# Value products of a chunk's last three key tiles issued together, in a causal attention and int8 layer on one core

## Chip, core and metric

The kernel runs on one core of a Trainium2 chip. The metric is the device time of one execution in microseconds, as a median of several runs. The profile is one further execution, taken by the hardware profiler.

## What is computed

Eight sequences of 1024 rows with 256 columns go through attention and an int8 product, each followed by a residual sum and a layer norm. The attention has 16 query heads on 4 key heads of width 16, a causal mask, and a position factor on queries and keys:

```python
xn = x * rsqrt(mean(x * x) + EPS) * norm_w
q, k = (xn @ w_q) * rf, (xn @ w_k) * rf        # 16 and 4 heads of 16
scores = einsum('brknd,bkmd->brknm', q5, k) / scale
p = softmax(where(causal, scores, -inf))
s = einsum('brknm,bkmd->brknd', p, v)
x = layernorm(x + (x + s @ w_o))
x = layernorm(x + ffn(x))                      # ffn: one scale for all x, int8 product, bias
```

## The kernel before

The batches of one sequence each run one after the other, as a software pipeline that is written out by hand for each engine. Engines meet by semaphores only, and each engine's queue is worked off in program order.

A batch has four units, each with four query heads that share the four key heads. A unit is two chunks of 512 queries. Chunk 0 has four key tiles of 128, chunk 1 has eight, so a unit has 12 steps (a chunk and a key tile) and a batch 48. The last four key tiles of each chunk lie on the diagonal: their steps cover 512, 384, 256 and 128 columns. For a step, TensorE makes four transposed scores (`scores_t`, line 721), one for each key head, into a ring of three PSUM banks. ScalarE takes the exponential of each into the tile `prob` (`exp`, line 916). GpSimd zeroes what lies above the diagonal (`mask`, line 1395). TensorE multiplies with the values (`times_v`, line 739): four heads, in column groups of 32, in float32, which the profile shows as eight matmuls in two passes of four. All steps of a chunk add up in one bank, `ps_o`. ScalarE copies that bank to `o_sb` after the chunk (`read_output`, line 926).

TensorE's order within a step `n` has four slots. Slot `h` issues score `h` of step `n + 1`. Slot 1 also issues the value product of step `n - 1`. Each slot then issues its share of `bank` matmuls (line 707), which make plain scores ahead of time, from which VectorE takes row maxima (lines 1099, 1103) for a later unit. Four banks of a second ring hold them. Projections and other jobs stand at the end of fixed steps (`JOBS`): the query projections of the next batch at steps 22, 23, 25 and 27, the output projection at 4, 6, 12 and 14.

The maxima go into the scores as three further rows of the queries. When the last maximum of the next unit is there, in the ninth step of a unit, GpSimd splits it into three bfloat16 parts (lines 1347 to 1353), TensorE transposes them (line 684, job "max"), ScalarE copies them two steps later (`max_rows`, line 887), and SyncE moves them with three transfers into the query tiles (`load_max`, line 534). The first score of a unit waits for these transfers:

```python
                if n % UNIT_STEPS == 0 and head == 0:
                    pe.wait_ge(max_in, (b * UNITS + u) * 48 + 48)
```

In the first five steps of unit 0, ScalarE also squares the rows of the next batch (`sumsq_pair`, line 863). After the attention of all batches comes the int8 part, for which tiles that are free by then serve as buffers (`z`).

Of the kernel before, what the change touches and what calls it, by code (L numbers as in the profile page):

```python
# [15 lines left out]
P = 128  # L16
NB, SEQ, DM = 8, 1024, 256
NH, NKV, DH = 16, 4, 16
TILES = SEQ // P
HALVES = DM // P  # L20
UNITS = NH // NKV
CHUNK = 512
# [3 lines left out]
VW = 32  # L26
# [5 lines left out]
STEPS_OF_UNIT = [(c, kt) for c in range(SEQ // CHUNK) for kt in range(4 * (c + 1))]  # L32
UNIT_STEPS = len(STEPS_OF_UNIT)
STEPS = UNITS * UNIT_STEPS


def step_of(n):
# [4 lines left out]
    return u, c, kt, q0, kt >= 4 * c  # L42


DIAGS_OF_UNIT = [i for i, (c, kt) in enumerate(STEPS_OF_UNIT) if kt >= 4 * c]
DIAGS = UNITS * len(DIAGS_OF_UNIT)

# [22 lines left out]
RING = 3  # L70
# [130 lines left out]
def attention_ffn(nc, x, w_q, w_k, w_v, w_o, norm_w, w8, wscale, bias, rope, out):  # L201
# [6 lines left out]
    ALU, ACT, AX = mybir.AluOpType, mybir.ActivationFunctionType, mybir.AxisListType  # L208
    F32, BF16, I32 = mybir.dt.float32, mybir.dt.bfloat16, mybir.dt.int32

    with ExitStack() as ctx:
        def sb(name, shape, dt=F32):
            return ctx.enter_context(nc.sbuf_tensor(name, shape, dt))
# [5 lines left out]
        rows = sb("rows", [P, NB, TILES, DM])  # L219
# [26 lines left out]
        vst = [sb(f"vst{p}", [P, TILES, NKV, VW]) for p in range(2)]  # L246
# [3 lines left out]
        max_parts = sb("max_parts", [P, 3, NKV * TILES], BF16)  # L250
        max_rows = sb("max_rows", [3 * NKV * TILES, P], BF16)
        masked = sb("masked", [P, 2, CHUNK], BF16)
        prob = sb("prob", [P, 3, NKV, CHUNK])
        w8_bf = prob[:, 1, 0].bitcast(BF16)[:, 0:HALVES * DM].rearrange("p (h n) -> p h n", h=HALVES)
        w8_sb = prob[:, 0].bitcast(I32).rearrange("p (h n) w -> p h (n w)", h=HALVES)
        o_sb = sb("o_sb", [P, 2, CHUNK])
        denoms = sb("denoms", [P, 8 * CHUNK // P])
        denom_inv = sb("denom_inv", [P, CHUNK])
        sT = sb("sT", [P, HALVES, SEQ])
        resid = sb("resid", [P, TILES, DM])  # L260
        stats = sb("stats", [P, TILES, 6])
        mean_var = sb("mean_var", [P, TILES, 2])
        var_eps = sb("var_eps", [P, TILES])
        rstd = sb("rstd", [P, TILES])
        shift = sb("shift", [P, TILES])
# [14 lines left out]
        z_mean_var = [sb(f"z_mean_var{p}", [P, TILES, 2]) for p in range(2)]  # L280
        z_rstd = [sb(f"z_rstd{p}", [P, TILES]) for p in range(2)]
        z_shift = [sb(f"z_shift{p}", [P, TILES]) for p in range(2)]
        z = [sT.rearrange("p h (a d) -> p (h a) d", d=DM), resid] + [prob[:, p].rearrange("p j (t d) -> p (j t) d", d=DM) for p in range(2)]


        ps_t = ctx.enter_context(nc.psum_tensor("ps_t", [P, RING, CHUNK], F32))
        ps_m = ctx.enter_context(nc.psum_tensor("ps_m", [P, JRING, CHUNK], F32))
        ps_o = ctx.enter_context(nc.psum_tensor("ps_o", [P, CHUNK], F32))
# [55 lines left out]
        pv_done = sem("pv_done")  # L344
# [17 lines left out]
        y_done = sem("y_done")  # L362
# [274 lines left out]
        def _(pe):  # L637
# [87 lines left out]
            def times_v(b, par, n):  # L725
                u, c, kt, q0, diag = step_of(n)
                pe.wait_ge(exped, (b * STEPS + n + 1) * NKV)
                if diag:
                    pe.wait_ge(maskd, b * DIAGS + diags_before(n) + 1)
                if kt == 0:  # L730

                    if isinstance(b, int) and b == 0 and n == 0:
                        pe.wait_ge(w8T_done, 1)
                    else:
                        pe.wait_ge(o_read, b * 8 + 2 * u + c)
                    if u == 0 and c == 0:
                        wait_read(pe, "vT", 0, b)
                for j in range(NKV):
                    last = pe.matmul(ps_o[VW * j:VW * (j + 1), q0:CHUNK], vst[par][:, kt, j], prob[:, n % 3, j, q0:CHUNK],  # L739
                                     start=kt == 0, stop=kt == 4 * c + 3)  # L740
                last.then_inc(pv_done, 1)

# [27 lines left out]
            def batch(b, par, prior, first, last):  # L770
                jobs = jobs_of(b, first, last)
                for n in range(STEPS):
                    for slot in range(SLOTS):
                        if n + 1 < STEPS:
                            scores_t(b, par, n + 1, slot)
                        elif not last:
                            scores_t(b + 1, 1 - par, 0, slot)
                        if slot == PV_SLOT:
                            if n:
                                times_v(b, par, n - 1)  # L780
                            elif not first:
                                times_v(b - 1, 1 - par, STEPS - 1)
                        for i in banks_at(n, first)[slot]:
                            if i < UNITS * NMB:
                                bank(b, par, i)
                            elif not last:
                                bank(b + 1, 1 - par, i - UNITS * NMB)
                    if n in jobs:
                        kind, i, of, other = jobs[n]
                        wait_place(kind, of, i)  # L790
                        job(kind, i, of, par ^ other, None, ring_bank(kind, of, i))

            every_batch(pe, batch)
            times_v(NB - 1, 1, STEPS - 1)

            b = NB - 1
            pe.wait_ge(bank_read, NB * UNITS * NMB)
# [48 lines left out]
        def _(act):  # L846
# [62 lines left out]
            def exp(b, n, head):  # L909

                u, c, kt, q0, _ = step_of(n)
                i = n * NKV + head
                if head == 0 and not (isinstance(b, int) and b == 0 and n < 3):
                    act.wait_ge(pv_done, b * STEPS + n - 2)
                act.wait_ge(scores, b * STEPS * NKV + i + 1)
                act.activation(prob[:, n % 3, head, q0:CHUNK], ps_t[:, i % RING, q0:CHUNK], ACT.Exp,  # L916
                               scale=DH ** -0.5).then_inc(exped, 1)

            def read_output(b, i):
# [8 lines left out]
            def normalise(b, t, half=0):  # L928

                if t % 4 == 0:  # L930
                    act.wait_ge(ln_chain, b * 3 + 3 * half + 3)
                act.activation(rows[:, b, t], resid[:, t], ACT.Identity, scale=rstd[:, t:t + 1],  # L932
                               bias=shift[:, t:t + 1]).then_inc(y_done, 1)

            for i in range(4):
# [54 lines left out]
            b = NB - 1  # L990
# [58 lines left out]
        def _(dve):  # L1049
            def job(kind, i, b, par, bank_):  # L1050

                if kind not in ("kv", "q", "wo"):
                    return
                wait_full(dve, kind, i, b)
                if kind == "kv":
                    if i == 0 and not (isinstance(b, int) and b == 0):
                        dve.wait_ge(rest_done, b * 6)
                    cols = slice(i * CHUNK, (i + 1) * CHUNK)
                    dve.tensor_tensor(qkv[0:64, 0, cols], bank_[0:64], rope_sb[0:64, cols], ALU.mult).then_inc(free["kv"], 1)
                elif kind == "q":  # L1060
                    half, c = divmod(i, 2)
                    cols = slice(c * CHUNK, (c + 1) * CHUNK)
                    if i == 2:
                        dve.wait_ge(rest_done, b * 6 + 2)
                        wait_full(dve, "vT", 0, b)
                    dve.tensor_tensor(qkv[:, 1 - half, cols], bank_, rope_sb[:, cols], ALU.mult).then_inc(free["q"], 1)
                elif kind == "wo":
                    if i == 0 and not (isinstance(b, int) and b == 0):
                        dve.wait_ge(y_done, b * 8)

                    dve.scalar_tensor_tensor(out=resid[:, 2 * i:2 * i + 2], in0=rows[:, b, 2 * i:2 * i + 2], scalar=2.0,  # L1071
                                             in1=bank_.rearrange("p (t n) -> p t n", t=2), op0=ALU.mult,
                                             op1=ALU.add).then_inc(free["wo"], 1)
                    wait_read(dve, "wo", i, b)
                    for t in (2 * i, 2 * i + 1):
                        last = dve.bn_stats(stats[:, t], resid[:, t])
                    last.then_inc(stats_done, 1)
                    if i == 0 and not (isinstance(b, int) and b == 0):
                        wait_apart(dve, ln_chain, b * 3)
                    wait_apart(dve, stats_done, b * 4 + i + 1)  # L1080
                    for t in (2 * i, 2 * i + 1):
                        last = dve.bn_aggr(mean_var[:, t], stats[:, t])
                    last.then_inc(mv_done, 1)
# [84 lines left out]
            for i in (1, 3):  # L1168
# [3 lines left out]
                t = slice(2 * i, 2 * i + 2)  # L1172
# [54 lines left out]
            row_amax(1, b)  # L1227
            dve.wait_ge(ln_chain, b * 3 + 6)
            for t in (TILES - 2, TILES - 1):
                dve.tensor_scalar(rows[:, b, t], resid[:, t], rstd[:, t:t + 1], shift[:, t:t + 1], ALU.mult,  # L1230
                                  ALU.add).then_inc(y_last, 1)
            row_amax(2, b)
            row_amax(3, b)
# [58 lines left out]
        def _(pool):  # L1292
# [97 lines left out]
            def mask(b, n):  # L1390

                u, c, kt, q0, _ = step_of(n)
                wait_apart(pool, exped, (b * STEPS + n + 1) * NKV)
                block_ = prob[:, n % 3, :, q0:q0 + P]
                pool.affine_select(out=block_, in_=block_, compare_op=ALU.is_ge, fill=0.0, base=0,  # L1395
                                   pattern=[[0, NKV], [1, P]], channel_multiplier=-1).then_inc(maskd, 1)

# [106 lines left out]
```

## Time and profile before

| | |
|---|---|
| median of three runs | 1194.09 us (1192.54 to 1194.39) |
| the profiled execution | 1196.73 us |
| its span, first to last instruction | 1194.6 us |
| TensorE busy | 1108.5 us, 93% |
| VectorE busy | 974.9 us, 82% |
| ScalarE busy | 886.4 us, 74% |
| GpSimd busy | 458.6 us, 38% |

The span starts with some 76 us of loading and first projections and ends with some 95 us of the int8 part. Between them lie the eight batches. On TensorE, a matmul's start is exact and its end is modelled, so distances between starts are read. A line of the timeline merges neighbours of one kind (x8 is one step's value product).

### The profile page before, as it was taken

The page shows a single profiled execution, that of the slowest core. Times are in us where ns is not written, and L with a number is a line of the kernel's source. Part 1 is how long each engine was busy: PE and PEld are TensorE (multiplying, and loading weights), DVE is VectorE, ACT ScalarE, POOL GpSimd, SP SyncE. Part 2 cuts the span into 40 slices and gives each one's busy share as a digit, 9 for nine tenths or more (in the row PEclk, how much of TensorE's full clock was granted, in tenths as well). Part 3 has the DMA queues.
Part 4 walks back from the last instruction along what each step waited for, and adds up shares of the span by engine and source line. Part 5 has one row for each costly group of instructions (what it writes and reads, how often), then busy time and mean ns, then how long its engine had stood idle before and what let it go on. Part 6 is the DMA issues. An engine that isn't in the chain of part 4 may idle for free.

```text
span 1194.6 us, 23014 instructions
## 1 busy us (share of the span) xinstructions
PE 1108.5 (93%) x7121; PEld 459.1 (38%) x7121; DVE 974.9 (82%) x3104; ACT 886.4 (74%) x2096; POOL 458.6 (38%) x666
## 2 busy tenths in 40 slices
PE   7699999999999999999999999999999999988574
PEld 4123433443334334443344334443344334323442
DVE  5787788888888888887888888788888888852797
ACT  4157778687778877786868877788868776875697
POOL 2013533335333633453433533364334542232245
PEclk8679999999999999999999999999999999999776
DMA  3544143104430343015320433024300432013276
GB/s 110 172 133 161 41 153 107 40 12 130 136 99 19 109 149 108 21 43 170 100 65 12 129 128 108 20 77 157 114 29 23 153 128 82 12 64 109 57 229 208
DMA packets 80217, 116.94 MB, mean 98 GB/s; under 512 B 21344, under 2 KB 38496, under 8 KB 80096
## 3 DMA queue, kind: packets, MB, share of 16 engines
q1 hardware_dynamic: 78896, 113.38, 30.4%
q10 hardware_dynamic: 1200, 2.10, 0.6%
q8 instruction: 57, 0.93, 0.3%
q14 instruction: 64, 0.52, 0.1%
HBM read 66.18 MB, written 48.48 MB: 96 GB/s over the span
## 4 chain that ended last, share of the span: by engine, by line
PE 67%; ACT 11%; issue 8%; DVE 6%; POOL 4%; DMA 2%; SPq 1%; ACTq 0%; POOLq 0%; DVEq 0%
PE ps_o L739 20%; PE ps_t L721 17%; PE ps_m L707 17%; ACT prob L916 6%; PE ps_m L692 4%; PE ps_m L675 4%; PE ps_m L670 3%; DVE masked L1099 2%; ACT junk L863 2%; DMA qst<-max_rows 1%; PE ps_m L664 1%; POOL z_rstd L1362 1%; SPq L534 1%; ACT xnT L1022 1%; ACT o_sb L926 1%
## 5 line engine op out<-in xcount | busy, mean ns | idle before, releaser
L916 ACT ACTIVATE prob<-ps_t 128x512 f32<-128x512 f32 (+3 forms) x1536 | 676.5, 498 | 230.1 <-PE ps_t L721 228.1
L1099 DVE CUSTOM_DVE_ANT_0 masked<-ps_m,causal 128x128 bf16<-128x128 f32 (+3 forms) x1024 | 445.8, 485 | 77.0 <-PE ps_m L707 71.9
L721 PE MATMUL ps_t<-qst,kst 99*128 99x512 bf16 (+3 forms) x1536 | 482.7, 330 | 10.5 <-DMA qst<-max_rows 6.0
L707 PE MATMUL ps_m<-kst,qst 96*128 96x512 bf16 (+3 forms) x1536 | 450.3, 336 | 11.8 <-DMA qst<-scratch 10.3
L1103 DVE TENSOR_REDUCE maxes<-ps_m 128x1 f32<-128x512 f32 x512 | 328.2, 684 | 44.8 <-PE ps_m L707 38.7
L1395 POOL TENSOR_SCALAR_AFFINE_SELECT prob<-prob 128x512 f32<-128x512 f32 x256 | 163.2, 638 | 486.7 <-ACT prob L916 486.6
L739 PE MATMUL ps_o<-prob,vst 128*32 128x512 f32 (+3 forms) x3072 | 328.8, 500 | 5.5 <-ACT o_sb L926 3.8
L707 PEld LDWEIGHTS ps_m<-kst,qst 96*128 96x128 bf16 x1536 | 144.3, 99 | 252.6 <-DVE maxes L1099 84.3
L721 PEld LDWEIGHTS ps_t<-qst,kst 99*128 99x128 bf16 x1536 | 147.9, 98 | 230.8 <-ACT prob L916 141.5
L739 PEld LDWEIGHTS ps_o<-prob,vst 128*32 128x32 f32 x3072 | 61.6, 108 | 120.7 <-issue 82.4
L1099 DVE DVE_READ_ACCUMULATOR2_ANT maxes<- 128x1 f32 x1024 | 85.0, 83 | 0.0
L692 PE MATMUL ps_m<-w_o_sb,sT 128*128 128x256 f32 x256 | 61.6, 386 | 0.0
L1333 POOL TENSOR_TENSOR rest<-qkv,parts 128x512 f32<-128x512 f32 x42 | 48.6, 1158 | 26.2 <-ACT parts L901 26.2
L675 PE MATMUL ps_m<-xnT,w_q_sb 128*128 128x512 f32 x120 | 56.4, 592 | 0.0
L1339 POOL TENSOR_TENSOR parts<-rest,parts 128x512 bf16<-128x512 f32 x42 | 48.7, 1160 | 12.8 <-ACT parts L907 12.8
L692 PEld LDWEIGHTS ps_m<-w_o_sb,sT 128*128 128x128 f32 x256 | 49.3, 194 | 8.6 <-DVE maxes L1103 0.3
L1377 POOL TENSOR_TENSOR sT<-sT,denom_inv 128x512 f32<-128x512 f32 x30 | 38.2, 1272 | 28.6 <-DMA denom_inv<-inverses 28.6
L932 ACT ACTIVATE rows<-resid,shift,rstd 128x256 f32<-128x256 f32 x62 | 38.1, 620 | 9.5 <-POOL shift L1366 9.5
L1071 DVE SCALAR_TENSOR_TENSOR resid<-rows,ps_m 128x512 f32<-128x512 f32 x32 | 22.0, 688 | 22.5 <-PE ps_m L692 22.5
L1324 POOL TENSOR_TENSOR xn<-rows,inv_rms 128x512 f32<-128x512 f32 x30 | 31.7, 1057 | 21.6 <-PE ps_m L664 20.8
L926 ACT ACTIVATE o_sb<-ps_o 128x512 f32<-128x512 f32 x64 | 39.0, 610 | 1.3 <-PE ps_o L739 1.3
L1387 POOL TENSOR_TENSOR xn<-rows,bias_sb 128x512 f32<-128x512 f32 x28 | 35.0, 1269 | 0.0
(121 smaller groups left out, 767.6 us busy)
## 6 DMA issues: line engine op xcount, KB each, us to landing
qst<-scratch SPq DMA_DIRECT2D x192, 128.0 KB, 2.9
outputs<-o_sb SPq DMA_DIRECT2D x63, 256.0 KB, 2.9
scratch<-parts SPq DMA_DIRECT2D x15, 768.0 KB, 4.2
sT<-outputs SPq DMA_DIRECT2D x31, 256.0 KB
denom_inv<-inverses SPq DMA_DIRECT2D x31, 256.0 KB
rows<-in_L_attn_x_dram SPq DMA_DIRECT2D x7, 1024.0 KB, 8.8
sums<-xn SPq DMA_DIRECT2D x28, 256.0 KB, 2.4
qkv<-sums SPq DMA_DIRECT2D x28, 256.0 KB, 3.6
```

The lines of the kernel that those rows point to most:

```text
L675: last = pe.matmul(bank_, w_q_sb[:, h, half * P:(half + 1) * P], xnT[:, h, c * CHUNK:(c + 1) * CHUNK], start=h == 0, stop=h == HALVES - 1)
L692: last = pe.matmul(bank_[:, t * DM:(t + 1) * DM], sT[:, h, at:at + P], w_o_sb[:, h], start=h == 0, stop=h == HALVES - 1)
L707: last = pe.matmul(ring[:, n * length:(n + 1) * length], qst[u // 2][0:KROWS, NKV * (u % 2) + j, qt * P:(qt + 1) * P], kst[par][0:KROWS, j ...
L721: pe.matmul(ps_t[:, i % RING, q0:CHUNK], kst[par][:, head, kt * P:(kt + 1) * P], qst[u // 2][:, NKV * (u % 2) + head, c * CHUNK + q0:(c + ...
L739: last = pe.matmul(ps_o[VW * j:VW * (j + 1), q0:CHUNK], vst[par][:, kt, j], prob[:, n % 3, j, q0:CHUNK], start=kt == 0, stop=kt == 4 * c + 3)
L916: act.activation(prob[:, n % 3, head, q0:CHUNK], ps_t[:, i % RING, q0:CHUNK], ACT.Exp, scale=DH ** -0.5).then_inc(exped, 1)
L926: act.activation(o_sb[:, i % 2], ps_o[:, :], ACT.Copy).then_inc(o_read, 1)
L1099: last = dve.tensor_tensor_reduce(masked[:, i % 2, m * length:(m + 1) * length], view[:, m, :], causal[:, CHUNK - length:CHUNK], 1.0, NEG, ...
L1103: last = dve.tensor_reduce(table[:, :, 0:1], view, AX.X, ALU.max)
L1333: pool.tensor_tensor(rest[:, cols], qkv[:, sec % 2, cols], parts[:, sec % 2, 0, cols], ALU.subtract).then_inc(rest_done, 1)
L1339: pool.tensor_tensor(parts[:, sec % 2, 2, cols], rest[:, cols], parts[:, sec % 2, 1, cols], ALU.subtract).then_inc(part3, 1)
L1395: pool.affine_select(out=block_, in_=block_, compare_op=ALU.is_ge, fill=0.0, base=0, pattern=[[0, NKV], [1, P]], channel_multiplier=-1).th ...
```

## The change

The value product of a step is no longer always issued one step later. `values_at(n)` lists the steps whose products are issued in step `n`. For the last three key tiles of each chunk (384, 256 and 128 columns) that is the step after the chunk's last one, all three in order; the others stay. A probability tile must then be kept longer, so `prob` gets four buffers instead of three, and an exponential waits for the step four before it instead of three before it. To make room, the residual sum is written over the input rows in `rows`, and the tile `resid` is gone. A wait of VectorE that guarded `resid` goes with it, and the int8 part takes a third `prob` buffer in its place.

```diff
+PROBS = 4
+TOGETHER = 3
+def values_at(n):
+    found = []
+    for m in range(max(0, n - TOGETHER), n):
+        c, kt = STEPS_OF_UNIT[m % UNIT_STEPS]
+        left = 4 * c + 3 - kt
+        if m + 1 + (left if left < TOGETHER else 0) == n:
+            found.append(m)
+    return found
...
-        prob = sb("prob", [P, 3, NKV, CHUNK])
+        prob = sb("prob", [P, PROBS, NKV, CHUNK])
...
-        resid = sb("resid", [P, TILES, DM])
...
                         if slot == PV_SLOT:
-                            if n:
-                                times_v(b, par, n - 1)
-                            elif not first:
-                                times_v(b - 1, 1 - par, STEPS - 1)
+                            for m in values_at(n):
+                                times_v(b, par, m)
+                            for m in values_at(STEPS) if n == 0 and not first else ():
+                                times_v(b - 1, 1 - par, m)
...
-            times_v(NB - 1, 1, STEPS - 1)
+            for m in values_at(STEPS):
+                times_v(NB - 1, 1, m)
...
-                if head == 0 and not (isinstance(b, int) and b == 0 and n < 3):
-                    act.wait_ge(pv_done, b * STEPS + n - 2)
+                if head == 0 and (b or n >= PROBS):
+                    act.wait_ge(pv_done, b * STEPS + n - PROBS + 1)
...
-                act.activation(rows[:, b, t], resid[:, t], ACT.Identity, scale=rstd[:, t:t + 1],
+                act.activation(rows[:, b, t], rows[:, b, t], ACT.Identity, scale=rstd[:, t:t + 1],
...
-                    if i == 0 and not (isinstance(b, int) and b == 0):
-                        dve.wait_ge(y_done, b * 8)
-
-                    dve.scalar_tensor_tensor(out=resid[:, 2 * i:2 * i + 2], in0=rows[:, b, 2 * i:2 * i + 2], scalar=2.0,
+                    dve.scalar_tensor_tensor(out=rows[:, b, 2 * i:2 * i + 2], in0=rows[:, b, 2 * i:2 * i + 2], scalar=2.0,
```

## Rows read from the trace of the kernel before

**Rows 1.** The page's busy times: engine, us, share of span, instructions.

```profile
PE 1108.5 (93%) x7121; PEld 459.1 (38%) x7121; DVE 974.9 (82%) x3104; ACT 886.4 (74%) x2096; POOL 458.6 (38%) x666
```

**Rows 2.** Timeline, one value product: start us, us, engine, line, operation, shapes, count [idle before].

```profile
502.71 0.38 PE L707 MATMUL ps_m<-kst,qst 96*128 96x512 bf16 x1
502.93 0.38 PE L721 MATMUL ps_t<-qst,kst 99*128 99x512 bf16 x1
503.24 0.16 PEld L739 LDWEIGHTS ps_o<-prob,vst 128*32 128x32 f32 x8 [0.43 <-issue]
503.24 0.64 PE L739 MATMUL ps_o<-prob,vst 128*32 128x512 f32 x4
503.70 0.61 PE L739 MATMUL ps_o<-prob,vst 128*32 128x512 f32 x4
504.24 0.10 PEld L707 LDWEIGHTS ps_m<-kst,qst 96*128 96x128 bf16 x1 [0.84 <-DVE maxes L1103]
504.24 0.34 PE L707 MATMUL ps_m<-kst,qst 96*128 96x384 bf16 x1
```

**Rows 3.** Timeline of ScalarE, SyncE and TensorE around one unit change.

```profile
583.78 0.26 ACT L887 ACTIVATE max_rows<-ps_m 96x128 bf16<-96x128 bf16 x1
584.07 1.91 SPq L534 DMA_DIRECT2D qst<-max_rows  x3
585.76 0.85 PE L739 MATMUL ps_o<-prob,vst 128*32 128x384 f32 x8
586.55 0.23 PE L721 MATMUL ps_t<-qst,kst 99*128 99x128 bf16 x1
586.89 0.38 PE L707 MATMUL ps_m<-kst,qst 96*128 96x512 bf16 x1
587.28 0.10 PEld L721 LDWEIGHTS ps_t<-qst,kst 99*128 99x128 bf16 x1 [0.34 <-DMA qst<-max_rows]
587.77 1.09 ACT L916 ACTIVATE prob<-ps_t 128x512 f32<-128x512 f32 x2 [0.40 <-PE ps_t L721]
588.04 0.64 PE L739 MATMUL ps_o<-prob,vst 128*32 128x256 f32 x8
588.61 0.39 PE L721 MATMUL ps_t<-qst,kst 99*128 99x512 bf16 x1
589.87 0.33 PE L721 MATMUL ps_t<-qst,kst 99*128 99x384 bf16 x1
590.13 0.43 PE L739 MATMUL ps_o<-prob,vst 128*32 128x128 f32 x8
590.49 0.34 PE L721 MATMUL ps_t<-qst,kst 99*128 99x384 bf16 x1
```

**Rows 4.** Waits of the whole span: who, for whom, us in total, times, longest.

```profile
PEld ps_t L721 <- DMA qst<-max_rows: 14.5, 25, 2.0
PE ps_o L739 <- ACT o_sb L926: 3.8, 18, 0.3
```

**Rows 5.** Timeline of ScalarE, exponentials of 512 columns in unit 0.

```profile
463.74 1.57 ACT L916 ACTIVATE prob<-ps_t 128x512 f32<-128x512 f32 x3
465.57 0.62 ACT L916 ACTIVATE prob<-ps_t 128x512 f32<-128x512 f32 x1
```

**Rows 6.** Unit 0: a stretch's us, ScalarE busy, clock, DMA; then TensorE's timeline.

```profile
458.50:468.50 10.00, 9.99 (x36) 1.00 0.66 199
...
465.37 0.39 PE L721 MATMUL ps_t<-qst,kst 99*128 99x512 bf16 x1
465.68 0.43 PE L739 MATMUL ps_o<-prob,vst 128*32 128x128 f32 x8
467.13 0.39 PE L721 MATMUL ps_t<-qst,kst 99*128 99x512 bf16 x1 [0.15 <-ACT prob L916]
```

**Rows 7.** Timeline of TensorE at the end of unit 3's first chunk.

```profile
567.74 0.59 PE L721 MATMUL ps_t<-qst,kst 99*128 99x512 bf16 x2
570.82 0.39 PE L721 MATMUL ps_t<-qst,kst 99*128 99x512 bf16 x1
```

**Rows 8.** Two long stands of TensorE in the timeline; a stretch by engine, with PEclk.

```profile
557.97 0.10 PEld L721 LDWEIGHTS ps_t<-qst,kst 99*128 99x128 bf16 x1 [2.02 <-DMA qst<-max_rows]
559.30:562.90 3.60, 3.60 (x24) 1.15 (x17) 1.91 (x5) 2.28 (x5) 0.64 (x1) 0.60 1.01 358
1069.47 0.60 PE L721 MATMUL ps_t<-qst,kst 99*128 99x512 bf16 x2 [1.21 <-DMA qst<-max_rows]
```

More of the change, by code:

```diff
@@ L34 @@
 STEPS = UNITS * UNIT_STEPS
+PROBS = 4
+assert STEPS % PROBS == 0
 def step_of(n):
@@ L42, in step_of @@
     return u, c, kt, q0, kt >= 4 * c
+TOGETHER = 3
[7 more added lines that the diff above has]
+    return found
+assert [m for n in range(STEPS + 1) for m in values_at(n)] == list(range(STEPS))
 DIAGS_OF_UNIT = [i for i, (c, kt) in enumerate(STEPS_OF_UNIT) if kt >= 4 * c]
@@ L282, in attention_ffn @@
         z_shift = [sb(f"z_shift{p}", [P, TILES]) for p in range(2)]
-        z = [sT.rearrange("p h (a d) -> p (h a) d", d=DM), resid] + [prob[:, p].rearrange("p j (t d) -> p (j t) d", d=DM) for p in range(2)]
+        z = [sT.rearrange("p h (a d) -> p (h a) d", d=DM)] + [prob[:, p].rearrange("p j (t d) -> p (j t) d", d=DM) for p in range(3)]
         ps_t = ctx.enter_context(nc.psum_tensor("ps_t", [P, RING, CHUNK], F32))
@@ L738, in times_v @@
                 for j in range(NKV):
-                    last = pe.matmul(ps_o[VW * j:VW * (j + 1), q0:CHUNK], vst[par][:, kt, j], prob[:, n % 3, j, q0:CHUNK],
+                    last = pe.matmul(ps_o[VW * j:VW * (j + 1), q0:CHUNK], vst[par][:, kt, j], prob[:, n % PROBS, j, q0:CHUNK],
                                      start=kt == 0, stop=kt == 4 * c + 3)
@@ L912, in exp @@
                 i = n * NKV + head
-                if head == 0 and not (isinstance(b, int) and b == 0 and n < 3):
-                    act.wait_ge(pv_done, b * STEPS + n - 2)
+                if head == 0 and (b or n >= PROBS):
+                    act.wait_ge(pv_done, b * STEPS + n - PROBS + 1)
                 act.wait_ge(scores, b * STEPS * NKV + i + 1)
-                act.activation(prob[:, n % 3, head, q0:CHUNK], ps_t[:, i % RING, q0:CHUNK], ACT.Exp,
+                act.activation(prob[:, n % PROBS, head, q0:CHUNK], ps_t[:, i % RING, q0:CHUNK], ACT.Exp,
                                scale=DH ** -0.5).then_inc(exped, 1)
@@ L1075, in job @@
                     for t in (2 * i, 2 * i + 1):
-                        last = dve.bn_stats(stats[:, t], resid[:, t])
+                        last = dve.bn_stats(stats[:, t], rows[:, b, t])
                     last.then_inc(stats_done, 1)
@@ L1229, in _ @@
             for t in (TILES - 2, TILES - 1):
-                dve.tensor_scalar(rows[:, b, t], resid[:, t], rstd[:, t:t + 1], shift[:, t:t + 1], ALU.mult,
+                dve.tensor_scalar(rows[:, b, t], rows[:, b, t], rstd[:, t:t + 1], shift[:, t:t + 1], ALU.mult,
                                   ALU.add).then_inc(y_last, 1)
@@ L1393, in mask @@
                 wait_apart(pool, exped, (b * STEPS + n + 1) * NKV)
-                block_ = prob[:, n % 3, :, q0:q0 + P]
+                block_ = prob[:, n % PROBS, :, q0:q0 + P]
                 pool.affine_select(out=block_, in_=block_, compare_op=ALU.is_ge, fill=0.0, base=0,
```

## The prediction

> **What bounds the kernel now.** I read the page's busy times first [rows 1]: TensorE is busy for 93% of the span, VectorE 82%, ScalarE 74%. So TensorE's queue is where time is gained or lost, and its start-to-start distances in the timeline say more than its busy time, because matmul ends are modelled.
>
> Call the eight matmuls of line 739 for one step a burst. In the timeline [rows 2], a 512-wide maxima matmul gives way to the next instruction after 0.22 us (502.71 to 502.93), but a 512-wide score takes 0.31 (502.93 to 503.24) when a burst follows: 0.09 us of entry. The burst's second pass starts 0.46 after its first, and the next other matmul 0.54 after that. By width, a burst takes 1.00 us at 512 columns [rows 2], 0.79 at 384, 0.57 at 256 and 0.36 at 128 (585.76 to 586.55, 588.04 to 588.61, 590.13 to 590.49) [rows 3]. That is 0.213 per 128 columns, so a 512-wide pass streams for 0.43: 0.03 is the change of pass and 0.11 the exit. Each burst pays 0.09 + 0.03 + 0.11 = 0.23 us beyond its columns.
>
> The waits view [rows 4] then shows who holds TensorE. One line matters most: the score of line 721 that opens a unit waits for the maxima rows' transfer, 25 times. There are 32 units; one of the 25 is the kernel's first, so 24 of the 31 unit changes wait. The other seven are the changes from unit 1 to unit 2, where a query projection stands ahead of the score. In the chain at one unit change [rows 3], ScalarE writes the maxima rows at 583.78, SyncE issues three transfers from 584.07 for 1.91 us, and the first score starts at 587.28, released by the transfer. Neither end of that chain depends on the bursts that the change moves: it begins in the unit's ninth step, two steps before the first burst that is held back.
>
> **The change, part by part.** *The joins.* Three bursts of 384, 256 and 128 columns become one long burst. Before, they cost 0.79 + 0.57 + 0.36 + 3 x 0.09 = 1.99 us. Joined, if a join costs what a change of pass costs: entry 0.09, columns 0.64 + 0.43 + 0.21, five changes of pass 0.15, exit 0.11: 1.63, of which 1.54 from its first start. That saves 0.36 per chunk, and 64 chunks give 23 us of TensorE time. A join between steps isn't in the trace. Its bounds are the change of pass (0.03) and a full exit and entry (0.23, no saving), so 0 to 23 us. I take the first, as it is nearest: same shapes, same output columns, and the eight weight loads stand at the burst's start (503.24, 0.16 us), so the second pass's weights go in under the first [rows 2].
>
> The Trainium skill, "TensorE: Matmul & The Clock Gate", section "The mechanism" in Part 3, says that a weight load overlaps a running matmul only when their row groups differ. All weights here use the same 128 rows, and the trace has them loaded under the running pass all the same, so here the measurement decides.
>
> *What the move costs at a unit change.* The burst of the third last step leaves its place ahead of the first score: TensorE arrives 0.79 + 0.09 = 0.88 us earlier at a score that already waits for its transfer (587.28), and stands there 0.88 longer. Behind that score two bursts used to run, 0.57 + 0.36 + 2 x 0.09 = 1.11; now 1.63. That is a loss of 0.52 instead of a gain of 0.36. Softmax adds to it. The long burst stands behind the second score of the step after, and the ring of three score banks makes that score wait for the third exponential of the new unit's first step. An exponential starts 0.49 after its score (587.28 to 587.77), three of them take 1.57 (one lasts 0.62, so they are 0.48 apart), and TensorE follows 0.06 after the last (465.31 to 465.37) [rows 3, 5, 6]. So from the transfer: 0.49 + 1.57 + 0.06 + 0.26 (score and entry, 589.87 to 590.13) = 2.38, plus 1.54 = 3.92 us until the next score. Before it was 590.49 - 587.28 = 3.21. Loss 0.71; bounds 0.52 and 0.71; 24 x 0.7 = 16.8 us.
>
> *Inside a unit, after its first chunk.* No transfer is waited for, so the end is TensorE's gain of 0.36 if nothing else is late. In unit 0 something is: ScalarE is busy 9.99 of 10.00 us between 458.5 and 468.5 [rows 6], squaring the next batch's rows between the exponentials, so the time freed ahead of the long burst can't be used. The long burst starts about where the last one did (465.68) and takes 1.54 - 0.36 = 1.18 more. TensorE's own wait for an exponential at 467.13 takes up 0.3 of that and ScalarE's small gaps ahead of it an estimated 0.2. I take 0.7, bounds 0.4 and 1.18; seven batches have it: 4.9 us. In unit 3, with the same rule: the first score of the chunk after (567.74) can come 0.79 earlier, 566.95; plus 0.49 + 1.57 + 0.06 + 0.31 + 1.54 gives 570.92, against 570.82 before [rows 7]. That is no gain. The other chunk ends (64 - 24 - 7 = 33, the one of unit 3 and the changes into unit 2 among them) lie between -0.36 and +0.5. Where projections stand between the bursts the freed time is worth something; I take -0.05 on average, -1.6 us.
>
> *The fourth probability buffer and the new wait.* An exponential's first head now waits for the step four before it. After a unit's change that step is the first of the long burst, 0.86 after its start (0.38 to the second pass, 0.48 for it to end, estimates from the passes in rows 2). The exponential, and behind it on ScalarE the copy of the output bank, come later by that. TensorE's next score stands behind the whole long burst (1.54), so this lies under the term above and is costed at nothing. If the burst were shorter, it would cost up to 0.3 per chunk. GpSimd's causal masks get ahead: only the last must be there, at the end of the long burst.
>
> *Residual in place.* VectorE and ScalarE run the same instructions on other addresses, and the wait that goes away is for copies done many steps before. No transfer is added or moved past another. Nothing either way.
>
> **The sum.** 16.8 + 4.9 - 1.6 = +20.1 us. Some lateness falls into waits that TensorE has anyhow, as for the copied output bank, 3.8 us in all [rows 4]; I take 3 off: +17. The profiled execution took 1196.73 us (span 1194.6, and 2.1 around it), so 1213.7; it stands 2.6 above the median of 1194.09, so I forecast a median of 1211.
>
> **The rivals.**
> *Freed time is used everywhere (faster).* TensorE is the bound at each chunk end, and the opening score's transfer lands early enough. 64 x 0.36 = 23 us less: 1171. For it: 93% busy. Against: the 24 waits. It decides from a transfer that lands 0.9 us ahead of its score; it lands just ahead of it now. Chance 0.07.
> *The two sides cancel.* At a unit change only 0.52 is lost, because softmax keeps up, and the other 40 chunk ends all gain 0.36: 24 x 0.52 - 40 x 0.36 = -2: 1192. ScalarE's 9.99 of 10.00 us speaks against it in unit 0. Chance 0.15.
> *Joins aren't hidden.* Each of 128 joins waits for a weight load of 0.10 (504.24) where 0.03 is reckoned: 128 x 0.07 = 9 more: 1220. Against it stand the eight loads at the burst's start [rows 2]. The Trainium skill's sentence on row groups, cited above, would make just this of a join. Chance 0.11.
> *The clock falls.* At 557.97 TensorE had stood idle for 2.0 us, and from 559.3 to 562.9 the granted clock was 0.60 of full, mostly its lower level of 1.2 GHz; a stand of 1.2 us came at 1069.47 [rows 8]. The new stands are 0.17 (586.89 + 0.22 to 587.28) + 0.88, about 1.05, nearer to the second. If half of the 24 were followed by such a fall, at 3.6 x 0.4 = 1.4 us each, that is 17 more: 1228. Chance 0.07.
>
> **How the numbers follow.** The forecast has a chance of 0.60. A change under 0.2% (2.4 us) can't be told from none. Faster by more: the first rival and a good third of the second, 0.13. Within: 0.09. Slower: the forecast and the last two, 0.78. The range takes in the cancelling case, the dearer joins and the bounds of the forecast's terms (24 x 0.52 with small gains inside the units below; 33 x 0.2 and seven of 1.18 above), 1190 to 1229; it leaves out the first rival and what joins and clock would add together. The forecast's own range is 1197 to 1227.
>
> **What would show it.** Right: in the profile after, the wait of line 721 for the maxima rows grows from 14.5 us to over 30 in some 25 times, each opening score still starting with its transfer; a long burst lasts 1.54 us, its steps 0.03 apart; TensorE's busy time falls by some 20 us while the span grows. In unit 0 the burst near the fifth step starts where ScalarE lets it. Wrong: opening scores that start without a wait, joins of 0.1 or more, or a unit that gets shorter by 0.7.

## The result and the profile after

The kernel after takes 1213.84 us (median of four runs, 1208.77 to 1216.02) against 1194.24 for the kernel before: a ratio of 1.0131, with a 95% interval of 1.0097 to 1.0164. By the medians that is 19.6 us slower, where 17 had been forecast. The ratio is not the quotient of the two medians (1.0164): it comes to 15.6 us, and its interval to 11.6 to 19.6, so the size is known to some 4 us only. The profiled execution took 1214.33 us, with a span of 1212.6. Its lines are shifted: 721 of before is 737 (scores), 707 is 723 (banks), 739 is 755 (value products), 916 is 933 (exponentials), 926 is 943 (output copy), 887 and 534 are 904 and 550 (maxima rows and their transfers).

The page's busy times, and the first line of its chain of work that ended last:

```profile
PE 1098.6 (91%) x7121; PEld 469.6 (39%) x7121; DVE 969.6 (80%) x3104; ACT 880.9 (73%) x2096; POOL 458.1 (38%) x666
PE 62%; ACT 10%; issue 8%; DVE 7%; DMA 5%; POOL 4%; SPq 3%; ACTq 0%; POOLq 0%; DVEq 0%
```

TensorE works 9.9 us less than in [rows 1] while the span grows by 18.0. In the chain of before, TensorE had 67%, transfers 2% and SyncE's queue 1%: time has gone from TensorE to the maxima rows' way into the query tiles. The waits of TensorE and of ScalarE (who, for whom, us, times, longest) say the same:

```profile
PEld ps_t L737 <- DMA qst<-max_rows: 32.8, 27, 2.3
PE ps_o L755 <- ACT o_sb L943: 2.2, 10, 0.3
ACT prob L933 <- PE ps_o L755: 57.6, 56, 1.9
```

The first answers to the first of [rows 4]: 14.5 us in 25 times have become 32.8 in 27. The third line has no counterpart before: an exponential now waits for the long burst in 56 places.

The same unit change as in [rows 3], timeline of ScalarE, SyncE, TensorE and its weight loads:

```profile
588.76 0.26 ACT L904 ACTIVATE max_rows<-ps_m 96x128 bf16<-96x128 bf16 x1
589.05 1.86 SPq L550 DMA_DIRECT2D qst<-max_rows  x3
...
591.13 0.38 PE L723 MATMUL ps_m<-kst,qst 96*128 96x512 bf16 x1
592.69 0.10 PEld L737 LDWEIGHTS ps_t<-qst,kst 99*128 99x128 bf16 x1 [1.51 <-DMA qst<-max_rows]
...
593.18 2.06 ACT L933 ACTIVATE prob<-ps_t 128x512 f32<-128x512 f32 x4 [1.57 <-PE ps_t L737]
...
594.81 0.34 PE L737 MATMUL ps_t<-qst,kst 99*128 99x384 bf16 x1
595.07 1.50 PE L755 MATMUL ps_o<-prob,vst 128*32 128x384 f32 x24
595.07 0.16 PEld L755 LDWEIGHTS ps_o<-prob,vst 128*32 128x32 f32 x8 [0.17 <-issue]
595.42 0.13 PEld L755 LDWEIGHTS ps_o<-prob,vst 128*32 128x32 f32 x4 [0.19 <-ACT prob L933]
595.75 0.56 PEld L755 LDWEIGHTS ps_o<-prob,vst 128*32 128x32 f32 x12 [0.19 <-issue]
...
595.99 1.38 ACT L933 ACTIVATE prob<-ps_t 128x384 f32<-128x384 f32 x3 [0.75 <-PE ps_o L755]
596.51 0.34 PE L737 MATMUL ps_t<-qst,kst 99*128 99x384 bf16 x1
```

The opening score starts at 592.69, released by its transfer, after TensorE's last start at 591.13. From it to the long burst are 595.07 - 592.69 = 2.38 us, the time that the prediction had put together from [rows 3, 5, 6]. The burst gives way after 1.44 (596.51), and the score behind it comes 3.82 after the opening score, where it had come 3.21 after it in [rows 3].

By the opening scores in the timeline (a unit's opening score is its first one), the first batch takes 0.6 us longer than before, the next six 14.1 (132.76 against 130.41 each), the last 4.6, and what lies around the batches 1.3 less: 18.0 in all.

The table sets stretches of a unit side by side. Each number is the time from the first score of one step to that of another (step 12 is the next unit's opening score), from the timeline's starts, as a median over the first seven batches. The last two kernels are experiments below; in both, an opening score hardly waits for its transfer.

| stretch, us | before | after | first part alone, old order | first part alone, joined at unit ends |
|---|---|---|---|---|
| unit 0, steps 0 to 2 | 3.99 | 4.60 | 3.98 | 4.93 |
| unit 0, steps 2 to 6 | 10.61 | 11.37 | 10.61 | 10.60 |
| unit 0, steps 9 to 12 | 6.98 | 6.99 | 6.79 | 6.07 |
| unit 1, steps 0 to 2 | 5.93 | 6.54 | 5.92 | 6.53 |
| unit 1, steps 9 to 12 | 9.46 | 8.90 | 9.46 | 8.90 |
| unit 2, steps 0 to 2 | 6.43 | 6.88 | 6.43 | 6.88 |
| unit 2, steps 9 to 12 | 7.10 | 7.34 | 6.97 | 6.23 |
| unit 3, steps 0 to 2 | 3.99 | 4.60 | 3.98 | 4.72 |
| unit 3, steps 9 to 12 | 7.10 | 7.11 | 6.97 | 6.22 |

After the change, the two steps behind an opening score take 0.61 longer in three units of four. The steps ahead of it get no shorter in units 0 and 3, whose successors wait for a transfer, and 0.56 shorter in unit 1, whose successor doesn't. Unit 2's successor waits as well. The steps ahead of it are 0.24 longer at the median, but single values lie between 7.08 and 8.82 in before and between 7.08 and 8.32 in after: the landing of the transfer scatters in both, and the 0.24 can't be put down to the order.

### The profile page after: what moved, and what is told of

It reads as the page before. It is cut to its first block, busy times and chain, and to the rows that moved or that the text cites. A ratio compares the mean times of both kernels' runs of the same rounds, so it can differ in the third digit from the quotient of the medians.

```text
span 1212.6 us, 23006 instructions
## 1 busy us (share of the span) xinstructions
PE 1098.6 (91%) x7121; PEld 469.6 (39%) x7121; DVE 969.6 (80%) x3104; ACT 880.9 (73%) x2096; POOL 458.1 (38%) x666
## 4 chain that ended last, share of the span: by engine, by line
PE 62%; ACT 10%; issue 8%; DVE 7%; DMA 5%; POOL 4%; SPq 3%; ACTq 0%; POOLq 0%; DVEq 0%
PE ps_o L755 17%; PE ps_t L737 17%; PE ps_m L723 14%; ACT prob L933 5%; PE ps_m L708 4%; PE ps_m L691 4%; DMA qst<-max_rows 4%; SPq L550 3%; PE ps_m L686 2%; DVE masked L1113 2%; ACT junk L880 1%; DVE maxes L1117 1%; DVE stats L1090 1%; PE ps_m L680 1%; POOL z_rstd L1376 1%
## 5 line engine op out<-in xcount | busy, mean ns | idle before, releaser
L1113 DVE CUSTOM_DVE_ANT_0 masked<-ps_m,causal 128x128 bf16<-128x128 f32 (+3 forms) x1024 | 443.5, 485 | 61.8 <-PE ps_m L723 57.6
L755 PE MATMUL ps_o<-prob,vst 128*32 128x512 f32 (+3 forms) x3072 | 302.2, 496 | 4.2 <-ACT o_sb L943 2.2
L755 PEld LDWEIGHTS ps_o<-prob,vst 128*32 128x32 f32 x3072 | 74.8, 109 | 117.5 <-issue 85.0
L708 PEld LDWEIGHTS ps_m<-w_o_sb,sT 128*128 128x128 f32 x256 | 48.4, 194 | 10.1 <-DVE maxes L1117 2.6
L949 ACT ACTIVATE rows<-rows,shift,rstd 128x256 f32<-128x256 f32 x62 | 38.1, 620 | 9.4 <-POOL shift L1380 9.4
L1085 DVE SCALAR_TENSOR_TENSOR rows<-rows,ps_m 128x512 f32<-128x512 f32 x32 | 22.0, 687 | 20.2 <-PE ps_m L708 20.2
```

The lines of the kernel that those rows point to most:

```text
L708: last = pe.matmul(bank_[:, t * DM:(t + 1) * DM], sT[:, h, at:at + P], w_o_sb[:, h], start=h == 0, stop=h == HALVES - 1)
L1113: last = dve.tensor_tensor_reduce(masked[:, i % 2, m * length:(m + 1) * length], view[:, m, :], causal[:, CHUNK - length:CHUNK], 1.0, NEG, ...
```

## The experiments

**The order alone.** The kernel after has the old order, its four probability buffers and the residual in the input rows:

```diff
-TOGETHER = 3
+TOGETHER = 1
```

> Each value product is issued one step after its own again, as in the kernel before; the fourth probability buffer, its longer wait and the residual in the input rows stay. Theory (all of the loss comes from where the products stand in TensorE's queue): no change against before, within 0.2%, about 1194 us, and the wait of the opening scores for the maxima rows is back near 14.5 us. Rival (buffers, the changed wait or the in-place residual cost time of their own): 5 us or more above before, with the loss spread over the batch rather than at chunk ends.

Measured: 1194.5 us, ratio to before 0.999 (0.9967 to 1.0014), with the wait for the rows back at 17.0 us. The buffer and the residual cost nothing that can be told, and the loss is the order's.

**First chunks and unit ends apart.** Joined only in the first chunk of each unit (the edit shown), or only in the second (`c == 1` in its place):

```diff
-        if m + 1 + (left if left < TOGETHER else 0) == n:
+        if m + 1 + (left if left < TOGETHER and c == 0 else 0) == n:
```

> The three products are joined only at the end of a unit's first chunk (32 of 64 places); at the unit ends they are issued as before. Theory: no transfer is waited for there, so only unit 0, where ScalarE is full, loses, some 0.7 us in seven batches; the others gain or lose little. 4 to 7 us above before, about 1199 us. Rival (every place off the unit ends gains what the joins save): 32 x 0.36 = 12 us or more below before, about 1182 us.

> The three products are joined only at the unit ends (the other 32 places). Theory: 24 of the unit changes lose 0.6 to 0.7 us each behind a transfer that lands no earlier, seven are about even: 13 to 16 us above before, about 1208 us, and the wait for the maxima rows is over 30 us, as in the changed kernel. Rival (the loss sits in unit 0's first chunk and in ScalarE): within 3 us of before.

Measured: first chunks 1203.23 us, 1.0054 (1.0031 to 1.0077); unit ends 1205.09, 1.0077 (1.0043 to 1.011). Against the old order on the same chip (1194.5) that is 8.7 and 10.6 us: more than the 4 to 7 expected of the first chunks, less than the 13 to 16 expected of the unit ends. Together they are 19.3 by the medians and 18.1 by the ratios, where the whole change has 19.6 and, against the old order's 0.999, 16.9. So the parts add up to the change within the noise, and the stretches show each in its own place: steps 2 to 6 of unit 0 as after with first chunks alone and as before with unit ends alone, and the other way round for steps 0 to 2. By the stretches' medians, first chunks cost 0.8 a batch (0.76 in unit 0, 0.14 in unit 1, 0.16 back in unit 3). In the two traces the first seven batches grow by 3.9 us in all, the last by 3.1 (118.1 us from its opening score to its last, against 115.0), and 2.5 lie around the batches.

**Two steps instead of three.** The kernel after, with TOGETHER = 2:

> Only the last two products of a chunk (256 and 128 columns) are issued together; the one of 384 columns keeps its place ahead of the opening score. Theory: nothing is taken away ahead of the transfer, the burst behind it starts 2.4 us after the transfer as softmax lets it and lasts some 0.8, so the next score comes 3.2 us after the transfer, as before; the units with projections gain 0.2 to 0.3: 2 to 6 us below before, about 1190 us, and the wait for the maxima rows stays near 14.5 us. Rival (joining as such delays, in proportion to what is joined): 5 to 10 us above before. Second rival (each join gives its 0.2 us everywhere): 64 x 0.23 = 15 us below.

Measured: 1194.24 us, 0.9982 (0.9958 to 1.0006), so no difference that can be told. Both rivals are out; the gain of 2 to 6 us that was expected isn't shown either, as four of the second to seventh batches take 129.2 us, like those of the old order without a late transfer. The pair of 256 and 128 columns takes 0.79 us where the two bursts had taken 0.57 + 0.36 and a second entry. The first of the three, which is left in its place, is also the only one that used to run ahead of the opening score, and steps 0 to 2 of unit 0 take 3.96.

**One transfer instead of three.** The three parts of the maxima rows go in one transfer, in the kernel before and after. The waits that count its landings go from 48 to 16 a unit (not shown):

```diff
-                for s in range(3):
-                    n = NKV * TILES
-                    dst = qst[u // 2][KROWS + s:KROWS + s + 1, h0:h0 + NKV].rearrange("o h (t q) -> o (h t) q", q=P)
-                    sp.dma_start(dst, max_rows[n * s:n * (s + 1), :]).then_inc(max_in, 16)
+                dst = qst[u // 2][KROWS:KROWS + 3, h0:h0 + NKV].rearrange("s h (t q) -> s (h t) q", q=P)
+                sp.dma_start(dst, max_rows[:, :]).then_inc(max_in, 16)
```

> The kernel before, with the three transfers of a unit's maxima rows made one (same bytes, one issue). Theory: the last of three issues starts 1.3 us after the first, so the rows land about 1.2 us earlier; the opening score waited 0.17 us in 24 places, so 2 to 5 us below before, about 1190 us, and the wait for the maxima rows nearly goes. Rival (the transfer is no bound of the kernel before, its wait would be filled by another): within 2 us.

> The changed kernel with the same single transfer. Theory (the freed time stands in front of the transfer): the opening score comes up to 1.1 us earlier in 24 places, so 20 us or more below the changed kernel, 1188 to 1195 us, and the wait for the maxima rows falls under 10 us. Rival (softmax and the long burst's place are the loss, the transfer only marks it): 5 us or less below the changed kernel, about 1210 us.

Measured: before 1186.81 us, 0.9921 (0.9891 to 0.995); after 1205.3, 1.0067 (1.004 to 1.0094). The joins still cost 18.5 us between the two. TensorE's waits for the rows, first in before with one transfer, then in after with one:

```profile
PEld ps_t L719 <- DMA qst<-max_rows: 7.6, 20, 1.7
```

```profile
PEld ps_t L735 <- DMA qst<-max_rows: 25.4, 25, 1.7
```

My reading of this edit missed. One transfer doesn't bring the rows earlier by the issues it saves: from its issue to the opening score the median is 3.09 us, against 3.17 with three. It brings them evenly (longest 3.21 instead of 4.89, the changes into unit 2 left out), and with that the kernel before takes some 10 us less. Part of this is the clock. In before it fell behind two late opening scores, at 557.97 ([rows 8]) and at 749.18 (0.59 of full from 749.30 to 752.90), and those two batches took 3.3 and 3.0 us longer than the mean of the other four of the second to seventh (129.4). With one transfer it stayed at its full 2.4 GHz through the batches (stretch view, clock third from the end):

```profile
80.00:1078.00 998.00, 978.72 (x6570) 392.77 (x6569) 833.37 (x2709) 782.87 (x1892) 410.44 (x585) 1.00 0.28 89
```

So one transfer didn't move the opening score forward, and this pair couldn't tell whether its transfer is to blame.

**The first part alone.** Only the first of the three parts is moved, and the score contracts 97 rows instead of 99:

```diff
-SROWS = KROWS + 3
+SROWS = KROWS + 1
...
-                for s in range(3):
+                for s in range(1):
...
-                    pe.wait_ge(max_in, (b * UNITS + u) * 48 + 48)
+                    pe.wait_ge(max_in, (b * UNITS + u) * 16 + 16)
```

> The kernel before, with only the first of the three bfloat16 parts of the maxima moved into the query tiles (the other two transfers and two rows of each score product are left out; the softmax is still divided by its own sum). All else of the chain stays, so the rows land 1.27 us earlier (two issues of 0.64). It is the base for the next run. Theory: like the kernel before with one transfer, about 1187 us, since the opening scores waited only 0.2 us. Rival (the transfer's landing is worth more): below 1180 us.

> The changed kernel with the same first part alone, landing 1.27 us earlier. With one whole transfer the rows landed only 0.08 us earlier by the median (3.09 against 3.17 us from issue to score), so that run did not tell the two theories apart; this one does. Theory (the transfer holds the opening score): it comes about 0.9 us earlier, the unit ends lose no more than the unwaited change from unit 1 to 2, which is even; what is left against the run of before with the first part is unit 0's 5 us, up to 8: about 1194 us. Rival (the long burst behind the score and softmax are the whole loss, the wait only marks it): still 17 to 20 us above the run of before with the first part, about 1205 us.

Measured: before 1181.13 us, 0.9866 (0.984 to 0.9891), between theory and rival and nearer the rival; after 1190.05, 0.995 (0.9926 to 0.9975), below even the theory. What the joins cost has fallen from 19.6 to 8.9 us by the medians, from 15.6 to 10.1 by the ratios, and over the second to seventh batch of the traces from 14.1 to 7.0. TensorE's waits for the rows, in before and then in after:

```profile
PEld ps_t L721 <- DMA qst<-max_rows: 0.3, 1, 0.3
```

```profile
PEld ps_t L737 <- DMA qst<-max_rows: 3.6, 7, 0.8
```

By these batches, half of the loss was the transfer's, then. What is left in them should be the first chunks, and the next pair shows that it is. The last batch adds another 6.0 us here (120.18 against 114.22). In it the clock was at 0.50 of full from 1041.7 to 1048.5 and from 1065.6 to 1069.0 in the changed kernel, and full throughout in the old order.

**Joins at unit ends without the wait.** The same with joins in second chunks only (the `c == 1` edit above), of two steps and of three:

> The kernel after with three edits: the opening score waits for the first part of the maxima alone (one transfer a unit instead of three, contracting 97 rows; the second and third part, which carry only the rounding residue of the maxima, are left out, and the softmax's shift with them), the products of the last two steps of a chunk are joined instead of three, and only in the second chunk of a unit. Theory (a join at the unit change is worth what it saves on TensorE once the opening score no longer hangs on a late transfer): each joined pair saves about 0.2 us before the opening score and costs less than that after it, so 0 to 3 us below the kernel before with the same first part (1181.13), 1178 to 1181. Rival (holding products back behind the opening score costs there whatever the score waited for): 2 to 6 us above it, 1183 to 1187.

> The same with three steps joined in the second chunk of each unit only, the first chunks in the order of before. With three transfers the same joins had cost 10.9 us in the run with joined unit ends alone (1205.09 against 1194.2). Theory (the loss at the unit change came from the opening score being held by its transfer while its products could no longer fill the wait): in the trace of the kernel after with the first part alone the three steps before the opening score last 0.71 to 0.74 us less than without joins and the two steps after it 0.60 to 0.95 us more, so the unit changes cancel: 1179 to 1184, about that of the kernel before with the same first part (1181.13). Rival (the long burst itself is what costs, by what ScalarE and the next score wait for it, with or without the transfer): most of the 10.9 us remain, 1188 to 1192.

Measured: two steps 1179.65 us, 0.9868 (0.984 to 0.9896); three steps 1182.85, 0.9893 (0.9867 to 0.9919). Three steps at unit ends cost 10.6 us above with three transfers, and 1.7 here, above the old order with the first part alone (1181.13; the two intervals overlap). The two ran on different chips; by the ratios to before on each chip it is 10.4 and 3.2. The rival, by which the long burst itself costs, wanted 1188 to 1192. The timeline of one unit change, first of the old order, then with three joined:

```profile
575.98 1.07 PE L739 MATMUL ps_o<-prob,vst 128*32 128x512 f32 x8
...
578.13 0.85 PE L739 MATMUL ps_o<-prob,vst 128*32 128x384 f32 x8
...
579.48 0.38 PE L721 MATMUL ps_t<-qst,kst 97*128 97x512 bf16 x1
...
580.23 0.64 PE L739 MATMUL ps_o<-prob,vst 128*32 128x256 f32 x8
...
582.32 0.43 PE L739 MATMUL ps_o<-prob,vst 128*32 128x128 f32 x8
582.68 0.34 PE L721 MATMUL ps_t<-qst,kst 97*128 97x384 bf16 x1
```

```profile
575.47 1.07 PE L755 MATMUL ps_o<-prob,vst 128*32 128x512 f32 x8
575.93 0.62 SPq L550 DMA_DIRECT2D qst<-max_rows  x1
...
578.23 0.38 PE L737 MATMUL ps_t<-qst,kst 97*128 97x512 bf16 x1
...
580.94 1.50 PE L755 MATMUL ps_o<-prob,vst 128*32 128x384 f32 x24
...
581.86 1.38 ACT L933 ACTIVATE prob<-ps_t 128x384 f32<-128x384 f32 x3 [1.09 <-PE ps_o L755]
582.38 0.34 PE L737 MATMUL ps_t<-qst,kst 97*128 97x384 bf16 x1
```

From the last whole burst to the opening score pass 3.50 us in the old order and 2.76 joined; from there to the score behind the last burst 3.20 and 4.15. The gain ahead of the opening score is there as soon as no transfer holds it, and it pays for most of the loss behind it. Over all unit changes it comes out even: in the traces a batch takes 128.76 us in the old order and 128.82 with joined unit ends (six batches, from the second's opening score to the eighth's). The loss is in the last batch again: its units 2 and 3 take 28.71 and 26.07 us, against 27.63 and 24.51, and in unit 3 the clock was at 0.50 of full from 1057.7 to 1061.0. With two steps a batch takes 128.44. In time that can't be told from 1181.13, but both are below either kernel of the change. With the first chunks joined too, a batch takes 129.93, 1.1 more.

**Unit 0's first chunk.** Two edits took aim at the 0.76 us of its steps 2 to 6. One keeps the old order there, in the kernel after with one transfer; the other moves ScalarE's squares in the kernel after to later steps:

```diff
-        if m + 1 + (left if left < TOGETHER else 0) == n:
+        if m + 1 + (left if left < TOGETHER and not (c == 0 and m < UNIT_STEPS) else 0) == n:
```

```diff
-SUMSQ_STEP = 1
-RMS_STEP = 5
+SUMSQ_STEP = 5
+RMS_STEP = 9
```

> As the run before, and unit 0's first chunk keeps the old order of products. Theory (ScalarE is full there): another 0.7 us in seven batches, 4 to 6 us below the run with one transfer alone, 1183 to 1190 us, below both kernels. Rival (unit 0's loss only moves to the next wait): no difference between the two.

> The changed kernel, with the squares of the next batch's rows on ScalarE moved from steps 1 to 4 to steps 5 to 8, and GpSimd's root after them; three transfers as there. Theory: with ScalarE free of them, the first chunk's end of unit 0 loses no more than unit 3's, so 4 to 6 us below the changed kernel, about 1208 us; the unit ends lose what they lost. Rival (the long burst itself, not ScalarE's side work, sets unit 0): no difference from the changed kernel.

Measured: old order there 1201.27 us, 4.0 below the 1205.3 of the same kernel without it. Squares later 1210.39, 1.0126 (1.0075 to 1.0176), which can't be told from the 1.0131 of after. The trace of the second tells more than its time. The stretch view of ten us from step 2 of unit 0 on, first in after, then with the squares later (length, then busy us of TensorE, weight loads, VectorE, ScalarE and GpSimd, each with its count; granted clock, transfers):

```profile
463.10:473.10 10.00, 8.90 (x73) 3.72 (x70) 7.72 (x25) 9.89 (x35) 4.37 (x6) 1.00 0.65 193
```

```profile
463.80:473.80 10.00, 9.68 (x87) 4.20 (x80) 8.53 (x27) 8.21 (x21) 3.13 (x4) 1.00 0.64 197
```

ScalarE is down from 9.89 to 8.21 us, and steps 2 to 6 take 10.35 us, a gain on the 10.61 of before. The kernel as a whole gained nothing that can be told, though, where 4 to 6 us were expected. Opening scores waited as long as in after (33.2 us), and unit 2's steps 9 to 12, which end with such a wait, took 7.74 at the median (7.34 in after, single values from 7.09 to 8.42); that the moved squares are behind this isn't shown. So the squares on ScalarE are shown to hold the joined order up in unit 0. How fast the old order would be there without them was not run, so what the joins alone cost there stays open.

## Why the prediction came out as it did

- **The opening score.** The mechanism held: pinned on its transfer, it starts no earlier, and what was held back comes behind it. The term was mis-sized: 0.71 a unit change was forecast, 0.61 measured, so 14.6 us for 24 changes instead of 16.8 (the last one had a fall of the clock besides, see the last batch below). The difference is the long burst's length (below); the 2.38 ahead of it came out as reckoned at the place shown. That the transfer is the cause is shown by the joined unit ends with and without its wait: in the second to seventh batch they cost nothing once the wait is gone (128.82 against 128.76 each).
- **The joins** are where the step failed. The prediction took a change of pass, and so a join, at 0.03 us each. In the after's timeline the first change does cost 0.03 (pass starts 595.07 and 595.42, 0.35 for 0.32 of columns). From the second on the passes follow at the rate of their columns (595.42 to 595.75, and 596.51 at the end), so changes and joins cost some 0.002. The long burst lasts 1.435 us instead of 1.54, and a chunk saves 0.46 instead of 0.36 on TensorE, 30 us in all. The rival of dearer joins falls with this. The Trainium skill's rule ("TensorE: Matmul & The Clock Gate", section "The mechanism" in Part 3), that a weight load overlaps a running matmul only when their row groups differ, isn't what this trace shows: the loads at 595.42 (x4) and 595.75 (x12) stand under running passes of the same 128 rows, and the passes don't wait for them. The same section of the Trainium skill also has loads into the background weight buffer pulled ahead of running matmuls, which would allow what this trace shows.
- **Unit 0's first chunk**: 0.7 forecast, 0.76 measured, but in six batches and not in seven: in the first, steps 2 to 6 take 9.99 before and 9.97 after. That makes 4.6 us instead of 4.9, near by two errors that cancel. In after's timeline, from step 2's first score:

```profile
463.87 0.27 PE L737 MATMUL ps_t<-qst,kst 99*128 99x256 bf16 x1
...
470.80 1.50 PE L755 MATMUL ps_o<-prob,vst 128*32 128x384 f32 x24
...
475.24 0.60 PE L737 MATMUL ps_t<-qst,kst 99*128 99x512 bf16 x2
```

  The long burst starts 6.93 after that score; before, the last single burst (465.68 in [rows 6]) came 7.04 after its own (458.64). Hardly any of the freed time is used (0.11), as forecast.
- **The other places** were forecast at -0.05 each, too coarse an average: unit 1's first chunk loses 0.14, unit 3's gains 0.16, the change from unit 1 to unit 2 gains 0.56 and loses 0.45, and the **last batch** was counted like the rest and loses 4.6: 1.4 in unit 1, 0.8 of it in the first chunk, and 2.3 in unit 3. In unit 3 the opening score came 1.55 us after TensorE's last start, and then the clock fell to 0.50 of full, 1.2 GHz. The long burst there lasts 2.72 us (1088.04 to 1090.76), against 1.435 in 62 of the 64 places (timeline, then the stretch view):

```profile
1088.04 2.79 PE L755 MATMUL ps_o<-prob,vst 128*32 128x384 f32 x24
...
1090.76 1.48 PE L737 MATMUL ps_t<-qst,kst 99*128 99x384 bf16 x4
...
1085.30:1092.10 6.80, 6.75 (x34) 1.94 (x34) 0.00 (x0) 3.74 (x8) 0.64 (x1) 0.50 0.21 80
```

  In all traces of this case, each last batch of 115.4 us or less has the full clock throughout, and each of 117.0 or more has such a stretch. What the first chunk of unit 1 loses there was not followed.
- **The clock**, a rival that was to add 17 us if half of the 24 stands brought a fall: two of them did, and before had two falls during its batches as well, so little of the loss comes from it.
- **The 3 us taken off for absorbed lateness** came, but not where they were put. The stretches of a batch add up to 2.8 us more, and six batches grew by 2.35 each, 2.5 less in all. It is not the output copy that takes this up (3.8 us of waits had become 2.2): two of the six batches before had late opening scores with a fall of the clock behind them (132.6 and 132.4 us, against 129.2 to 129.6), and after has one such batch (134.7, against 132.0 to 132.2 in four). So the prediction took 3 off for a reason that wasn't the one. The errors of the terms partly cancel, and that the total came so near is in part luck: forecast +17.0, measured +18.0 in the span, +19.6 by the medians and +15.6 by the ratio.
- **The exponential behind the long burst**, costed at nothing: it waits, 57.6 us in all, and at 595.99, 0.92 after the burst's start where 0.86 was reckoned. The next score follows the burst without a wait of its own (596.51), and joined unit ends cost 1.7 us or nothing once the transfer is out of the way. So the price was next to nothing at those places. In first chunks it can't be parted from ScalarE's load; a fifth buffer was not tried.
- **TensorE's busy time** should have fallen by some 20 us and fell by 9.9. The product line's own busy time fell by 26.6 (328.8 to 302.2); why the union of modelled matmul ends shrank less was not followed.
- **Freed time used everywhere** is right only where an opening score doesn't hang on its transfer: 0.56 to 0.75 a unit change, and the loss behind the score eats it.

## What to carry to other kernels

In this kernel, work that stands in the queue ahead of a wait fills it for free; moved behind, it costs its whole length, and joining it saves only the joins. So ask of each freed microsecond whether the next thing in the queue is ready, and measure that by taking the wait away, not by making the work shorter. Here the lateness of one small transfer was worth nearly as much as the whole change: rows that land evenly, or a smaller transfer, gain 10 and 16 us in the old order (1186.81 and 1181.13 against 1197 on the same chips).

## What the runs showed that was not expected

A join of bursts at the same output columns costs about 2 ns; only the first change of pass in a burst costs 27 ns (0.347 us for 0.320 of columns).

A stand of some two microseconds doesn't always bring the clock down. In the kernel after, two opening scores came late; the weight-load row of one, the stretches of both, and the stretches behind them (columns as above; the clock is the third number from the end):

```profile
564.13 0.10 PEld L737 LDWEIGHTS ps_t<-qst,kst 99*128 99x128 bf16 x1 [2.26 <-DMA qst<-max_rows]
...
561.80:565.40 3.60, 1.67 (x9) 0.59 (x8) 3.10 (x11) 1.28 (x5) 0.96 (x2) 1.00 0.05 9
565.40:569.00 3.60, 3.60 (x38) 1.62 (x37) 2.37 (x6) 2.83 (x7) 0.64 (x1) 1.00 0.99 354
...
888.50:890.50 2.00, 0.45 (x3) 0.11 (x3) 1.51 (x6) 0.45 (x3) 2.00 (x3) 1.00 0.04 8
890.50:894.00 3.50, 3.50 (x10) 1.18 (x9) 2.09 (x6) 2.28 (x4) 1.66 (x3) 0.54 0.00 0
```

Behind the first the clock stayed at its full 2.4 GHz; behind the second it was 0.54 of full for 3.5 us, mostly its lower level of 1.2. What tells the two apart stays open. In after, 24 opening scores came 1.07 us or more behind TensorE's last start; one more of them was followed by a fall, the last batch's at 1085.28 after 1.55 us (see above). In before there were three, and the clock fell behind two, after 2.07 and 1.93 us.

One transfer of 24 KB lands no sooner than three of 8 KB issued 0.64 us apart, as measured above (3.09 and 3.17 us from the first issue to the score). One of 8 KB had landed by 2.30 us after its issue at the place shown above (575.93 to 578.23).
